# The transpose of the row maxima, moved behind the next batch's first maximum product

**Profiler page.** The page is one execution under the profiler, slowest core; times in us unless marked ns, Lnnn a source line. Parts: engine busy times, 40 slices in busy tenths (PEclk is TensorE's granted clock), DMA queues, the critical chain, the costliest instruction groups (busy, mean ns, idle before and its releaser), DMA issues.

```text
span 308.9 us, 6900 instructions
## 1 busy us (share of the span) xinstructions
PE 259.6 (84%) x2020; PEld 207.2 (67%) x2020; DVE 191.4 (62%) x576; ACT 169.3 (55%) x398; POOL 130.1 (42%) x246
## 2 busy tenths in 40 slices
PE   0575899999999999999999978759999999999600
PEld 0463567766776677667667746439999999999500
DVE  6268767778886988887989788745741211111235
ACT  2223267777876777786777756545333333333324
POOL 5321023143324423463853454721577775455500
PEclk9996599999999999999999999798999999999965
DMA  4991015452444153121121020434666887664076
GB/s 105 298 300 35 2 38 181 160 173 77 142 170 163 39 180 150 36 46 38 47 53 36 20 57 26 114 120 104 195 181 175 254 232 198 176 197 146 9 215 192
DMA packets 43093, 39.21 MB, mean 127 GB/s; under 512 B 5413, under 2 KB 34859, under 8 KB 43058
## 3 DMA queue, kind: packets, MB, share of 16 engines
q1 hardware_dynamic: 40786, 34.56, 40.1%
q0 software_dynamic: 2272, 4.22, 3.8%
HBM read 19.60 MB, written 15.16 MB: 113 GB/s over the span
## 4 chain that ended last, share of the span: by engine, by line
PE 62%; DVE 11%; DMA 8%; issue 4%; SPq 3%; ACT 3%; POOL 2%; POOLq 0%; DVEq 0%
PE p_mix L813 13%; PE p_max L617 8%; PE p_v L641 7%; DVE nmax L1071 7%; PE p_b L824 6%; PE p_v L824 5%; PE p_mix L630 5%; PE p_x L586 3%; DMA k_p<-k_t 3%; PE p_b L659 2%; PE p_k L593 2%; SPq L346 2%; POOL slots L511 2%; DMA ctx_sb<-results 2%; PE p_x L605 1%
## 5 line engine op out<-in xcount | busy, mean ns | idle before, releaser
L1071 DVE TENSOR_REDUCE nmax<-p_max 128x4 f32<-128x512 f32 x128 | 85.2, 682 | 7.8 <-PE p_max L617 6.6
L904 ACT ACTIVATE prob<-p_mix 128x512 f32<-128x512 f32 x128 | 73.4, 596 | 20.5 <-PE p_mix L630 19.1
L630 PE MATMUL p_mix<-u_t,k_p 128*128 128x256 f32 x256 | 57.2, 316 | 2.2 <-DMA u_t<-nmax_t 1.9
L617 PE MATMUL p_max<-k_p,u_t 128*128 128x512 f32 x128 | 54.9, 454 | 3.8 <-DVE nmax L1071 2.2
L630 PEld LDWEIGHTS p_mix<-u_t,k_p 128*128 128x128 f32 x256 | 43.1, 197 | 12.7 <-ACT prob L904 7.1
L994 ACT ACTIVATE hid_t<-p_mix 128x512 f32<-128x512 f32 x39 | 23.3, 597 | 49.1 <-PE p_mix L813 49.1
L556 POOL DMA_INDIRECT results<-ys,dest x39 | 38.3, 983 | 26.8 <-DVE dest L1412 17.9
L813 PE MATMUL p_mix<-xs_t,w 128*128 128x128 f32 x312 | 44.7, 287 | 0.1
L813 PEld LDWEIGHTS p_mix<-xs_t,w 128*128 128x128 f32 x312 | 38.6, 195 | 2.1
L511 POOL DMA_INDIRECT slots<-rows_x,slot x32 | 32.0, 999 | 9.9 <-issue 7.3
L641 PE MATMUL p_v<-prob,v_pad 128*32 128x256 f32 x512 | 35.1, 391 | 0.0
(11 more groups left out here) (190 smaller groups left out, 426.7 us busy)
## 6 DMA issues: line engine op xcount, KB each, us to landing
w<-in_L_ffn_w1s_dram SPq DMA_DIRECT2D x39, 256.0 KB
slots<-zeros SPq DMA_DIRECT2D x17, 451.5 KB, 3.3
k_p<-k_t SPq DMA_DIRECT2D x64, 64.0 KB, 2.1
xs<-slots SPq DMA_DIRECT2D x39, 64.5 KB
w_all<-in_L_ffn_w2s_dram SPq DMA_DIRECT2D x8, 256.0 KB, 5.3
slots<-zeros SPq DMA_DIRECT2D x8, 193.5 KB, 3.4
x_sb<-results SPq DMA_DIRECT2D x4, 256.0 KB, 4.3
ctx_sb<-results SPq DMA_DIRECT2D x4, 256.0 KB, 4.9
```

The source lines that it names most:

```text
L617: nc.tensor.matmul(p_max[k % 2][:, :], u_t[u][:, g, t, :], k_p[u][:, g, :, :].rearrange("p q s -> p (q s)"), start=True, stop=True).then_i ...
L630: m = nc.tensor.matmul(p_mix[h % 2][:, 256 * k:256 * k + 256], k_p[u][:, h // 2, HALF * (h % 2) + k, :], u_t[u][:, h // 2, :, :].rearrange ...
L904: nc.scalar.activation(prob[:, h // 2, HALF * (h % 2):HALF * (h % 2) + HALF, :].rearrange("p k n -> p (k n)"), p_mix[h % 2][:, :], ACT.Exp ...
L1071: nc.vector.tensor_reduce(nmax[:, :, k % G, k // G], p_max[k % 2][:, :].rearrange("p (n s) -> p n s", s=S), AX.X, ALU.max, negate=True).th ...
```

**Timings so far.**

- time, median of 3 runs: 314.46 us (314.02 to 315.36)
- profiled execution: its time, its span: 310.83 us, 308.9 us
- busy: PE, DVE, ACT, POOL: 84%, 62%, 55%, 42%
- PE busy from 50 to 70 us and from 70 to 90 us: 19.34 and 19.30 of 20.00 us
- chain that ended last, largest shares: PE 62%, DVE 11%, DMA 8%
- one maximum product (L617) on that chain, at full clock: 0.23 to 0.24 us
- one `find_max` (L1071), mean: 682 ns, 128 of them
- PE idle before `turn_max` (L622), for `find_max`: 5.2 us in all, 16 times, longest 0.9
- PE idle before a maximum product, for the DMA of the keys: 1.6 us in all, 4 times, longest 0.5
- PE idle before a score product, for the DMA of the maxima: 1.9 us in all, 2 times, longest 1.3
- from issue to landing of a DMA of the keys: 2.0 / 2.1 / 4.9 us (least, median, most)
- granted clock of PE, 30 to 50 us; from 50 to 195 us: 0.75; 1.00

**Reference program.**

```python
q1 = jnp.einsum('bshd,hed->bshe', qh, wq1)
k1 = jnp.einsum('bshd,hed->bshe', kh, wk1)
...
s1 = jnp.einsum('bshe,bthe->bhst', q1, k1) / scale
s2 = jnp.einsum('bshe,bthe->bhst', q2, k2) / scale
attn = jax.nn.softmax(s1, axis=-1) - gain * jax.nn.softmax(s2, axis=-1)
o = jnp.einsum('bhst,bthe->bshe', attn, vp)
mean = jnp.mean(o, axis=-1, keepdims=True)
var = jnp.mean(jnp.square(o - mean), axis=-1, keepdims=True)
o = (o - mean) / jnp.sqrt(var + EPS)
out = o.reshape(B, S, D) @ wo.T
```

**Change tried.**

`turn_max` of batch i+1 no longer stands at the end of step i, but in step i+1 between the first two maximum products of batch i+2. It waits for the same semaphores at the same counts as before, and VectorE's order is as it was.

```diff
@@ in the tensor block, before the steps
             for k in range(4, 8):
                 score_max(0, 0, k)
-            pe.wait_ge(q_kept, 3)
-            turn_max(0)
...
@@ step(i, u, ...)
                 maxima(0)
+                if i < B - 1:
+                    pe.wait_ge(q_kept, 2 * i + 3)
+                else:
+                    pe.wait_ge(max_kept, i)
+                turn_max(i)
                 maxima(1)
                 if most:
                     pe.wait_ge(max_kept, i + 1)
...
                 if most:
                     turn_q(i + 2, 1)
                 score_mix(i, u, 7)
-                if more:
-                    if most:
-                        pe.wait_ge(q_kept, 2 * i + 5)
-                    else:
-                        pe.wait_ge(max_kept, i + 1)
-                    turn_max(i + 1)
```

**Effect.** Run time went up by 1.3%.

With the transpose of the maxima behind the next batch's first maximum product the kernel took 316.88 us (median of 4 runs, 315.38 to 318.32) against 314.24 us before (4 runs, 311.60 to 315.36): a ratio of 1.0131 with a 95% interval of 1.0081 to 1.0182. Taken on 314.24 us that is 4.1 us more, between 2.5 and 5.7. The plain medians lie only 2.6 us apart, at the low end of that interval. The change made the kernel slower, by more than its measurement is uncertain.

What follows compares the result with a forecast made beforehand. TensorE was taken to bound the kernel where the change acts (busy 19.3 of 20 us). Terms 1.3 + 1.0 - 0.3 gave +2.0 us at most, taken as 1.5 for slack: 316.0 us, range 314.2 to 317.3.

Steps and rivals of the forecast that it cites:

- The gap is no gain: TensorE's 0.20 to 0.25 us wait before the turn only moves behind the second maximum product: about 0.0 us in ten ordinary boundaries.
- Late keys now hold up the turn: Where spread keys land late, the turn now stands behind that wait: 0.4 us lost in the boundary shown.
- Five late boundaries: Boundaries where the first maximum product is late for keys: four lose 1.3 us together, the fifth, step 14, about 1.0 us.
- The four middle boundaries: Four of the five boundaries with late keys, without step 14's: 0.3 to 0.4 us lost at each, 1.3 us counted.
- the one before step 14: Fifth late boundary: turn goes from 181.21 to about 182.2, so the score product comes about 1.0 us later.
- A discount on the sum: Over the whole kernel, later slack absorbs some of the at most +2.0 us, so 1.5 us is taken.
- 0.3 us gained at the first step: At the first step, at half clock, the transpose isn't bound by VectorE's copy: perhaps 0.3 us gained.

**Why the prediction missed the size.**

**The gap is no gain: right.** The prediction said that the 0.20 us in which TensorE waits for the last maximum only moves, since the next transpose waits for VectorE's copy of the turned maxima. With three of the four stores of the keys left out in both kernels, so that the keys were early, eleven steps took 114.32 us in the new order and 114.37 in the old. The gap of TensorE was not its bound there: the chain from the last maximum through the turn and the copy to the next transpose was. The Trainium skill, in "PSUM — Partial Sum Buffer", section "Engine vs sequencer instructions", says that matmuls start and complete in program order. The traces agree: in the changed kernel no transpose of the maxima overtakes a maximum product, even where this one waits 1.66 us for its keys while the maxima are ready.

**Late keys now hold up the turn: right, and this is the main cause of the loss.** The prediction said that the turn, which ran ahead of the wait for the keys, now stands behind it. The maxima are ready, but their turn stands behind a product that waits for the DMA of the next batch's keys. With the turn moved only at the nine boundaries (between one step and the next) with late keys the kernel took 318.92 us against 313.43 before, ratio 1.0150; moved only at the rest, 312.90 us, ratio 0.9973. With keys that land about 2 us earlier the two orders were 1.1 us apart by their medians and 0.8 by their ratios, where the full kernels are 2.6 and 4.1 apart. From the landing of late keys to the next transpose it takes 0.95 us in the new order and 0.54 in the old, so one late boundary costs 0.41 us, which the prediction had as 0.3 to 0.4.

**Five late boundaries: wrong, and this is the step that failed.** The prediction put "about 0.0 us in ten such boundaries" for the ordinary ones, and counted as late only the five where TensorE was seen waiting or starting late in the trace of the old order. The changed kernel waited at nine. At three more (batches 9, 11 and 13) the keys had landed just as the turn ended in the old order, so nothing showed: the product started 0.12 to 0.15 us behind the turn, as it does where the keys are long there. But the new order asks for them 0.5 us earlier, since the turn no longer stands ahead of the product. With one store of four, the product of these boundaries started 4.06 to 4.07 us behind the store in the old order and 3.58 us in the new one, and four stores take 4.07 us to land. The sum would have needed this comparison. The three cost 1.78 us. At a fourth (batch 6) the last store took 3.7 us to land instead of 2.0; it cost 1.23 us. Together 3.0 us that were not in the sum. At 0.41 us a boundary, an estimate from the price above, the order's own share in these four is 1.6 us; most of the rest is keys that landed later in this one execution, which the old order would have paid for too. The four middle boundaries that had been counted cost 1.31 us, as predicted (1.3), and the one before step 14 1.09 us (1.0).

The count also rested on one execution of the kernel before, of 310.83 us, when its median was 314.46, and so probably on fewer late keys than usual. Leaving out three of the four stores gained the old order 2.4 us by the medians, where TensorE had waited only 1.6 us for keys in that execution.

**A discount on the sum: wrong, by this pair of profiles.** The prediction took 1.5 of its 2.0 us because slack behind would absorb some. Of the 4.6 us that had built up by the first score product of step 15 nothing was given back by the end; the spans are 5.1 us apart.

**0.3 us gained at the first step: about right, and small.** The prediction expected it since the clock was at half there and the copy did not bind. From the first turn to the next transpose it took 1.11 us in the old place, 0.75 us moved. The changed kernel reached this transpose 1.03 us earlier than the kernel before, but two other kernels with the first turn moved reached it later (34.22 us with one store of four, 34.52 us with only the boundaries with keys in time moved, against 34.02), so the rest is how the start of an execution varies.

That the predicted time, 316.0 us, lies near the 316.88 measured is partly luck. The difference was forecast at 1.5 us, less than half of the 4.1 that the ratio gives; it is only 2.6 us by the plain medians.

**What to carry to other kernels.**

A gap in front of a waiting instruction is not free room if what fills it has a wait of its own: on an engine that takes its matmuls in order the ready work then pays for the late data. And one profile of a kernel whose transfers vary is one draw: look where its time lies among the others before counting its waits. Before moving an instruction over another, look at what each waits for, and compare landing times with when the engine would ask in the new order, not with the waits the old order shows; keys that land just as they are asked for show as no wait, and have no room either. Here a filler without the wait for the keys, or keys stored earlier (with one store instead of four, which leaves out three quarters of them, the new order's median came 1.3 us under that of the kernel before and the old order's 2.4 us), would be the thing to look for; neither was tried as a working kernel.

**What the runs showed beside it.**

Four stores of 64 KB, issued 0.65 us apart by one engine, landed as a set 4.07 us behind the first issue where nothing delayed them: 1.95 us of issuing and 2.1 us for the last. The Trainium skill, in "DMA: Bandwidth & Descriptors", section "Anatomy of one DMA — SWDGE (gpsimd) path", puts a fixed cost of about 2.0 us on a DMA of the gpsimd path. These stores are issued by SP and go by another path (the hardware queue q1 of the profile), but their 2.1 us, with the moving of the data, is near that figure.

The last store of a set sometimes took over 3 us. At the boundary of batch 6, which cost most, an instruction fetch was moving at the same time. The answer on DMAs for 91.7 to 94 us of the changed kernel, where the last store took 3.7 us:

```profile
q1 hardware_dynamic: 423, 0.19, 41.0%
q8 instruction: 1, 0.02, 3.9%
issues: line engine op xcount, KB each, median us to landing
k_p<-k_t SPq DMA_DIRECT2D x1, 64.0 KB, 3.7
```

and the same stretch of the kernel before, which had no such fetch in it and where the last stores took 2.0 us:

```profile
q1 hardware_dynamic: 432, 0.20, 42.3%
issues: line engine op xcount, KB each, median us to landing
k_p<-k_t SPq DMA_DIRECT2D x2, 64.0 KB, 2.0
```

That is a coincidence in time; that the fetch delays the store was not tested.
